# Scores and weighing of a windowed attention in eight array tiles, as two separate bursts

**Trace summary.** How to read it: one execution, slowest core, us unless ns; L and a number is a source line. 1 busy time by engine, 2 the same in 40 slices (tenths; PEclk the granted TensorE clock), 3 DMA queues, 4 the chain that set the end, 5 groups by cost and what they waited for, 6 DMA issues and landing times. The chain is left out here.

```text
span 7321.9 us, 158672 instructions
## 1 busy us (share of the span) xinstructions
PE 6728.4 (92%) x55494; PEld 3927.1 (54%) x55494; DVE 4934.4 (67%) x10360; ACT 4003.5 (55%) x7175; POOL 3192.8 (44%) x1555
## 2 busy tenths in 40 slices
PE   7999999989989989999699999999999999999998
PEld 3444444444444444444366666666666666666665
DVE  5666666666633346555477777777777777777776
ACT  3454445544523324444466666666666666666665
POOL 1101110111000001111477777777777777777775
PEclk9999999999989979999799999999999999999999
DMA  0000000000000000000112222222222222122122
GB/s 33 4 1 1 4 1 1 4 1 1 1 24 0 0 9 1 1 1 1 41 44 46 59 50 44 44 65 44 44 62 46 45 60 50 43 44 66 43 46 56
DMA packets 334456, 206.79 MB, mean 28 GB/s; under 512 B 240521, under 2 KB 268849, under 8 KB 333249
## 3 DMA queue, kind: packets, MB, share of 16 engines
q1 hardware_dynamic: 333632, 196.17, 11.3%
HBM read 39.70 MB, written 2.10 MB: 6 GB/s over the span
## 5 line engine op out<-in xcount | busy, mean ns | idle before, releaser
L1617 POOL TENSOR_TENSOR D_roped<-D_by_cos,D_by_sin 128x1024 f32<-128x1024 f32 x388 | 919.7, 2370 | 845.9 <-DVE D_by_sin L1927 845.9
L1619 POOL TENSOR_TENSOR D_rnorm<-D_norm_c,const_minus_half 128x16 f32<-128x16 f32 x388 | 1134.8, 2925 | 0.0
L488 DVE TENSOR_REDUCE A_att_part_max<-A_psum 128x1 f32<-128x512 f32 x1024 | 660.7, 686 | 192.2 <-PE A_psum L372 192.0
L1623 POOL TENSOR_TENSOR D_roped<-D_roped,D_rnorm 128x1024 f32<-128x1024 f32 x388 | 738.4, 1903 | 55.7
L1878 ACT ACTIVATE D_probs<-D_probs 128x512 f32<-128x512 f32 x384 | 241.8, 630 | 939.1 <-DVE D_probs L1953 934.3
L478 POOL TENSOR_TENSOR A_att_inverse_wide<-A_att_inverse,A_att_one 128x512 f32<-128x512 f32 x64 | 66.6, 1040 | 1529.6 <-DVE A_att_inverse L499 1529.6
L381 PEld LDWEIGHTS A_psum<-const_ident,A_att_probs 128*128 128x128 f32 x4096 | 442.2, 142 | 428.9 <-issue 258.5
L1932 DVE TENSOR_REDUCE D_norm<-D_square 128x8 f32<-128x512 f32 x776 | 527.8, 680 | 210.7 <-ACT D_square L1864 210.7
L449 ACT ACTIVATE A_att_probs_t<-A_psum 128x512 f32<-128x512 f32 x512 | 305.0, 596 | 579.5 <-PE A_psum L381 579.5
L446 ACT ACTIVATE A_att_probs<-A_psum,A_att_neg_max 128x1024 f32<-128x1024 f32 x512 | 566.1, 1110 | 93.0 <-DVE A_att_neg_max L493 93.0
L1864 ACT ACTIVATE D_square<-D_psum 128x512 f32<-128x512 f32 x776 | 467.3, 602 | 269.2 <-DVE D_by_sin L1927 219.8
(11 more groups left out here) (262 smaller groups left out, 13806.7 us busy)
## 6 DMA issues: line engine op xcount, KB each, us to landing
D_values<-D_values SPq DMA_DIRECT2D x1544, 64.0 KB, 2.0
D_k_t<-D_k_t SPq DMA_DIRECT2D x386, 64.0 KB, 2.3
D_x_chunk<-D_xb SPq DMA_DIRECT2D x98, 128.0 KB, 2.6
D_x_tile<-D_xa SPq DMA_DIRECT2D x390, 32.0 KB, 1.9
D_table<-local_rotary SPq DMA_DIRECT2D x14, 640.0 KB, 6.3
B_w<-gated_w SPq DMA_DIRECT2D x2, 2048.0 KB, 10.6
D_q_w<-local_qkv SPq DMA_DIRECT2D x7, 512.0 KB, 3.6
D_k_w<-local_qkv SPq DMA_DIRECT2D x7, 512.0 KB, 5.3
```

The source lines that it names most:

```text
L488: dve.tensor_reduce(self.part_max[:, h, c:c + 1], self.scores[h][:, c * CH:(c + 1) * CH], AX.X, ALU.max).then_inc(self.part_maxed, 1)
L1617: pool.tensor_tensor(roped[:, which, :], by_cos[:, which, :], by_sin[:, which, :], ALU.add).then_inc(cos_sin_added, 1)
L1619: pool.tensor_tensor(rnorm[:, which, :], norm2_c[:, which, :], consts["minus_half"][:, 0:H], ALU.pow).then_inc(rnorm_made, 1)
L1623: pool.tensor_tensor(heads, heads, rnorm[:, which, :].unsqueeze(2).to_broadcast([P, H, DH]), ALU.mult).then_inc(qk_normed, 1)
```

**Old kernel.**

- median of 3 executions: 7323.25 us (7322.42 to 7333.04)
- profiled execution: 7323.65 us, its span 7321.9 us
- PE busy: 6728.4 us (92%)
- PEld busy: 3927.1 us (54%)
- DVE busy: 4934.4 us (67%)
- ACT busy: 4003.5 us (55%)
- POOL busy: 3192.8 us (44%)
- mean granted clock of PE: 0.973 of full speed

**Computes.**

```python
def local_attention(q, k, v):
    b, h, n, d = q.shape
    w = WINDOW                      # 32
    nw = n // w
    bq, bk, bv = (a.reshape(b, h, nw, w, d) for a in (q, k, v))
    bk2, bv2 = look(bk), look(bv)   # each window with the one before it: 64 keys
    ...
    sim = jnp.einsum('bhwie,bhwje->bhwij', bq, bk2) * QK_SCALE
    sim = jnp.where(mask, -jnp.finfo(sim.dtype).max, sim)
    attn = jax.nn.softmax(sim, -1)
    out = jnp.einsum('bhwij,bhwje->bhwie', attn, bv2)
    return out.reshape(b, h, n, d)
```

**Modification.**

- Each product of two heads becomes two products: stationary 64 x 32, moving 64 x 64, on the 64 rows of its head. Four windows times two heads stand in eight tiles of the array. The zero blocks of keys and values are gone, so ACT fills each by one copy over 128 partitions in place of two over 64, and a bank now holds one head of each of the eight pairs (probs, outs and sums are laid out to match).
- A tile now begins with masks and its scores; the values' and queries' projections follow, and then comes the weighing of the tile before. The banks and the orders of ACT and DVE are dealt out anew: ACT squares keys' projections last, DVE takes the weighed banks after the queries' rotary products, and the feed-forward's gates follow W.
- Values have four places in place of two, and the inverted sums two in place of one.

The diff, cut to its core:

```diff
@@ -1402,12 +1402,14 @@
         q_t = sb("q_t", [P, 2, GROUPS, P])
-        k_t = sb("k_t", [P, 2, GROUPS, 2 * KEYS])
-        values = sb("values", [P, 2, 4, 2, GROUPS, DH])
-        neg_max, sums, inverse = sb("neg_max", [P, H]), sb("sums", [P, H]), sb("inverse", [P, H])
-        probs, probs_t = sb("probs", [P, S]), sb("probs_t", [P, GROUPS, P])
-        outs, outs_t = sb("outs", [P, S]), sb("outs_t", [P, 8, P])
+        k_t = sb("k_t", [P, 2, GROUPS, KEYS + WIN])
+        values = sb("values", [P, 4, 4, GROUPS, DH])
+        neg_max, sums, inverse = sb("neg_max", [P, 2, GROUPS]), sb("sums", [P, 2, GROUPS]), sb("inverse", [P, 2, 2, GROUPS])
+        probs, probs_t = sb("probs", [P, GROUPS, 2, DH]), sb("probs_t", [P, GROUPS, P])
+        outs, outs_t = sb("outs", [P, GROUPS, 2, DH]), sb("outs_t", [P, 8, P])
         x_chunk, xn, sq, xc = sb("x_chunk", [P, CH]), sb("xn", [P, CH]), sb("sq", [P, CH]), sb("xc", [P, CH])
@@ -1433,29 +1436,31 @@
         HEADS = [M0, M1, E0, E1]
-        ORDER = [[V0, V1, Q0, Q1, O0, O1, QT0, QT1, K0, K1, KT0, KT1, PT0, PT1, W],
-                 [V0, V1, Q0, Q1, O0, O1, QT0, QT1, K0, K1, CENTER, KT0, KT1, PT0, PT1, W, VAR],
-                 [V0, V1, Q0, Q1, O0, O1, SPREAD, QT0, QT1, K0, K1, KT0, KT1, G0, U0, G1, U1, G2, U2, PT0, PT1, W],
-                 [V0, V1, Q0, Q1, O0, O1, QT0, QT1, K0, K1, KT0, KT1, DOWN, PT0, PT1, W]]
-        BANK = {M0: 0, M1: 1, E0: 2, E1: 3, V0: 4, V1: 5, Q0: 6, Q1: 7, O0: 2, O1: 3, QT0: 4, QT1: 5, K0: 0, K1: 1, KT0: 2, KT1: 3,
-                PT0: 4, PT1: 5, W: 6}
-        BANKS = [BANK, {**BANK, CENTER: 6, W: 7, VAR: 6},
-                 {**BANK, SPREAD: 0, K0: 1, K1: 6, G0: 7, U0: 4, G1: 5, U1: 2, G2: 3, U2: 6, PT0: 7, PT1: 5, W: 4},
-                 {**BANK, DOWN: 6, W: 7}]
-        ACT_ORDER = [[V0, V1, O0, Q0, O1, QT0, Q1, QT1, KT0, K0, KT1, K1, PT0, PT1],
-                     [V0, V1, O0, Q0, O1, QT0, Q1, QT1, CENTER, KT0, K0, KT1, K1, PT0, PT1],
-                     [V0, V1, O0, Q0, O1, QT0, Q1, QT1, KT0, K0, KT1, K1, G0, G1, G2, PT0, PT1],
-                     [V0, V1, O0, Q0, O1, QT0, Q1, QT1, KT0, K0, KT1, K1, PT0, PT1]]
+        FLOW = [[M0, M1, V0, V1, Q0, Q1, E0, E1, QT0, QT1, K0, K1, KT0, KT1, O0, O1, PT0, PT1, W],
+                [M0, M1, V0, V1, Q0, Q1, E0, E1, QT0, QT1, K0, K1, KT0, KT1, O0, O1, PT0, PT1, CENTER, W, VAR],
+                [M0, M1, V0, V1, Q0, Q1, E0, E1, QT0, QT1, K0, K1, KT0, KT1, SPREAD, O0, O1, PT0, PT1, W, G0, U0, G1, U1, G2, U2],
+                [M0, M1, V0, V1, Q0, Q1, E0, E1, QT0, QT1, K0, K1, KT0, KT1, DOWN, O0, O1, PT0, PT1, W]]
+        ORDER = [[v for v in flow if v not in HEADS] for flow in FLOW]
+        BANK = {M0: 0, M1: 1, V0: 2, V1: 3, Q0: 4, Q1: 5, E0: 6, E1: 7, QT0: 2, QT1: 3, K0: 0, K1: 1, KT0: 2, KT1: 3, O0: 4, O1: 5,
+                PT0: 6, PT1: 7, W: 2}
+        BANKS = [BANK, {**BANK, CENTER: 4, VAR: 3},
+                 {**BANK, SPREAD: 4, O0: 5, O1: 2, W: 3, G0: 4, U0: 5, G1: 2, U1: 6, G2: 7, U2: 3},
+                 {**BANK, DOWN: 4, O0: 5, O1: 2, W: 3}]
+        ACT_ORDER = [[V0, V1, QT0, Q0, QT1, Q1, KT0, KT1, O0, O1, PT0, K0, PT1, K1],
+                     [V0, V1, QT0, Q0, QT1, Q1, KT0, KT1, O0, O1, PT0, K0, PT1, CENTER, K1],
+                     [V0, V1, QT0, Q0, QT1, Q1, KT0, KT1, O0, O1, PT0, K0, PT1, K1, G0, G1, G2],
+                     [V0, V1, QT0, Q0, QT1, Q1, KT0, KT1, O0, O1, PT0, K0, PT1, K1]]
+        EXP_AT, BIAS_AT = [V1, QT0], PT0
         DVE_ORDER = [[Q0, Q1, K0, K1, W],
                      [Q0, Q1, K0, K1, W, VAR],
-                     [Q0, Q1, SPREAD, K0, K1, U0, U1, U2, W],
+                     [Q0, Q1, SPREAD, K0, K1, W, U0, U1, U2],
                      [Q0, Q1, K0, K1, DOWN, W]]
         LAST = [O0, O1, W, CENTER, VAR, SPREAD, G0, U0, G1, U1, G2, U2, DOWN]
-        LAST_BANK = {E0: 2, E1: 3, O0: 4, O1: 5, W: 6, CENTER: 7, VAR: 0, SPREAD: 1, G0: 2, U0: 3, G1: 4, U1: 5, G2: 6, U2: 7, DOWN: 0}
+        LAST_BANK = {E0: 6, E1: 7, O0: 4, O1: 5, W: 2, CENTER: 3, VAR: 0, SPREAD: 1, G0: 2, U0: 3, G1: 4, U1: 5, G2: 6, U2: 7, DOWN: 0}
         TAKERS = {"unit": ORDER, "act": ACT_ORDER, "dve": DVE_ORDER}
@@ -1551,17 +1559,16 @@
                 for h in range(2):
-                    rows = slice(h * DH, (h + 1) * DH)
-                    sp.dma_start(k_t[rows, 1 - p, :, h * KEYS:h * KEYS + WIN], k_t[rows, p, :, bass.ds(h * KEYS + P + ends * (1 - 2 * h) * KEYS, WIN)]).then_inc(keys_staged, 16)
+                    sp.dma_start(k_t[rows[h], 1 - p, :, 0:WIN], k_t[rows[h], p, :, bass.ds(P + ends * WIN, WIN)]).then_inc(keys_staged, 16)
                     low, high = slice(h * DH, h * DH + WIN), slice(h * DH + WIN, (h + 1) * DH)
-                    sp.dma_start(values[low, to, 0, h, :, :], values[high, 1 - to, 3, h, :, :]).then_inc(values_staged, 16)
-                    sp.dma_start(values[high, to, 0, h, :, :], values[low, to, 1, h, :, :]).then_inc(values_staged, 16)
-                    sp.dma_start(values[low, to, 2, h, :, :], values[high, to, 1, h, :, :]).then_inc(values_staged, 16)
-                    sp.dma_start(values[high, to, 2, h, :, :], values[low, to, 3, h, :, :]).then_inc(values_staged, 16)
+                    sp.dma_start(values[low, to, 0, :, :], values[high, (to - 1) % VALUES, 3, :, :]).then_inc(values_staged, 16)
+                    sp.dma_start(values[high, to, 0, :, :], values[low, to, 1, :, :]).then_inc(values_staged, 16)
+                    sp.dma_start(values[low, to, 2, :, :], values[high, to, 1, :, :]).then_inc(values_staged, 16)
+                    sp.dma_start(values[high, to, 2, :, :], values[low, to, 3, :, :]).then_inc(values_staged, 16)
@@ -1658,6 +1665,11 @@
+            def turn_pairs(src, bank):
+                for m in range(4):
+                    mm = pe.transpose(psum[:, bank, m * P:(m + 1) * P], src[:, m, :, :].rearrange("p h d -> p (h d)"), consts["ident"])
+                mm.then_inc(unit, 1)
             def turn_queries_or_keys(u, m, bank):
@@ -1678,29 +1690,30 @@
-            def make_scores(half, p):
-                for g in range(half * HALF, (half + 1) * HALF):
-                    at = (g % HALF) * P
+            def make_scores(p):
+                for g in range(GROUPS):
                     for w in range(4):
-                        keys = k_t[:, p, g, :].rearrange("p (h k) -> p h k", k=KEYS)[:, :, WIN * w:WIN * w + DH]
-                        mm = pe.matmul(score(half)[windows[w], at:at + P], q_t[:, p, g, windows[w]], keys, start=False, stop=(g % HALF == HALF - 1))
-                mm.then_inc(scored, 1)
+                        for h in range(2):
+                            mm = pe.matmul(score(h)[windows[w], g * DH:(g + 1) * DH], q_t[rows[h], p, g, windows[w]],
+                                           k_t[rows[h], p, g, WIN * w:WIN * w + DH], start=False, stop=(g == GROUPS - 1))
+                            if g == GROUPS - 1 and w == 3:
+                                mm.then_inc(scored, 1)
                 half = (PT0, PT1).index(u)
-                pe.wait_ge(exped, 2 * n + half + 1)
-                turn_unit(probs[:, half * CH:(half + 1) * CH], bank)
+                pe.wait_ge(exped, 2 * n + 2)
+                turn_pairs(probs[:, half * HALF:(half + 1) * HALF, :, :], bank)
-                for half in range(2):
-                    for g in range(half * HALF, (half + 1) * HALF):
-                        at = (g % HALF) * P
-                        for w in range(4):
-                            mm = pe.matmul(weighed_bank(half)[windows[w], at:at + P], probs_t[:, g, windows[w]], values[:, p, w, :, g, :],
-                                           start=True, stop=True)
-                    mm.then_inc(weighed, 1)
+                for g in range(GROUPS):
+                    for w in range(4):
+                        for h in range(2):
+                            mm = pe.matmul(weighed_bank(h)[windows[w], g * DH:(g + 1) * DH], probs_t[rows[h], g, windows[w]],
+                                           values[rows[h], p, w, g, :], start=True, stop=True)
+                            if g == GROUPS - 1 and w == 3:
+                                mm.then_inc(weighed, 1)
@@ -1772,18 +1785,22 @@
                             bank_free(g, q, v)
+                        pe.wait_ge(keys_staged, 32 * (n + 1))
+                        pe.wait_ge(values_staged, 128 * (n + 1))
+                        pe.wait_ge(act_took, count("act", g - (q == 0), (q - 1) % 4, KT1))
                         put_masks(4 * in_batch(u) + q)
-                        pe.wait_ge(act_took, count("act", g - (q == 0), (q - 1) % 4, PT1))
-                        pe.wait_ge(values_staged, 128 * (n + 1))
-                        for v in (E0, E1):
+                        make_scores(p)
+                        for v in FLOW[q]:
+                            bank = BANKS[q][v]
+                            if v == E0:
+                                weigh((n_in_layer(u, q) - 1) % VALUES)
+                            if v in HEADS:
```

(102 more changed lines are left out.)

**Predicted.** PE was taken as the bound of stage D; of 8 + 3.4 us a chunk saved on it, some 6 remain after returned waits, times 48 chunks 290 us, to about 7035. Likeliest was 7050 us, range 6920 to 7400.

**Outcome.** The kernel now needs 3.3% less time.

The changed kernel took 7081.85 us (median of 4, 7070.15 to 7093.11) against 7322.84 us, a ratio of 0.9668 with a 95% interval of 0.9649 to 0.9687: 241 us less.

What follows compares the result with a forecast made beforehand.

Steps and rivals of the forecast that it cites:

- PE bounds stage D before: In a four-tile chunk of stage D, PE is busy 72.25 of 77 us, against 61.06 for DVE and 52.01 for ACT.
- Each burst (all products of the scores, or of the weighing, of one tile) falls from 2.0 to about 1.0 us, 8 us of PE a chunk: Scores and weighing: if all eight tiles overlap, 128 half-width records take about 1.0 us and PE loses 8 us a chunk.
- ACT's 2.3 us a tile are off the path: Copies on ACT: four over 128 partitions replace eight over 64, at 0.584 us each, 2.3 us a tile less, off the path.
- The waits before masks and weighing, 3.4 us a chunk, mostly go: PE's waits of 85.0 and 59.6 us over 171 tiles should mostly go, as PT1's copy no longer directly precedes the weighing.
- DVE gives 8 to 10 us of waits a chunk back: DVE keeps 61 us a chunk; waits for masks and scores and at gates return 8 to 10 us, chunk 70 to 71.
- The strongest way to the other side, bursts that double in length: Scores and weighing bound by issue or loads: at 30 ns a record, bursts of 3.8 us, near 7880; at 25 ns, 7620.
- If bursts only keep their length, 7180: Scores and weighing: if pairs merely pace at today's burst length, only the waits go, giving about 7180 us.

**Why the prediction was right, and where it was wrong.**

The forecast was 7050 us, from 6920 to 7400; the kernel took 7081.85 us. The direction and the size were right; of the terms of the sum several were not, and their errors cancelled. A chunk of four tiles was to lose 8 us of PE's busy time and 3.4 us of waits and to get some 5 us of waits back; it lost 1.4 us of busy time and 3.6 us of idle time, 5.0 in all against a forecast of some 6. That the time came within 0.5% of the forecast is luck in good part.

The main cause of the measured outcome is that PE no longer waits for ACT. Before the change it stood 190 us of a 3000 us stretch behind ACT's squares, feed-forward input and transposed probabilities; after it, 15 us. Two parts of the change do this together: ACT fills values and keys with one copy of 593 ns each where it needed two (12.6 us of ACT a tile before, 10.0 after), and the order puts other work between ACT's results and their use. With the order and the copies changed but the products of scores and weighing in their old four array tiles the kernel took 7152.64 us: 170 of 241 us. With the copies alone split again it took 7300.29 us, so 218 us hang on them. With half of the copies left out of the kernel before it took 7233.57 us, 89 us less. The shares do not add up, as each part pays only where the others let it; the order alone was not run.

- *PE bounds stage D before*: right, and it still does. It is busy 97% of the stretch after (2920.67 of 3000 us).
- *Each burst (all products of the scores, or of the weighing, of one tile) falls from 2.0 to about 1.0 us, 8 us of PE a chunk*: this step failed. That eight array tiles overlap was right, since records step every 11.1 to 12.5 ns where they stepped every 29 to 31 ns; but the bursts came to 1.55 and 1.67 us. The two bursts themselves got 3.1 us a chunk shorter, and PE's busy time fell by only 1.4 us (4 x 0.35): other products got longer, the output projection from 1.95 to 2.03 us a tile, the values' from 1.94 to 2.02, the transposes of queries and keys from 2.07 to 2.14; why is not shown. The term was mis-sized because it scaled with the moving columns alone. Halving these once more brought the step only from 11.1 to 9.5 ns, and halving the stationary columns only to 10.6 ns. Against the form with four array tiles the short bursts save 0.58 us of busy time a tile and give 0.25 us back as idle time, 0.14 us of it in stops inside the scores; they are worth 71 us.
- *ACT's 2.3 us a tile are off the path*: this step failed too. The size was right (12.58 - 10.04 = 2.5 us a tile), the place was wrong. The prediction quoted the waits of masks and weighing, whose named releaser was ACT, and yet put ACT's time off the path, with ACT busy for only 52 of 77 us. With the copies alone split again 218 of the 241 us were gone. That share of busy time did not show that ACT was late.
- *The waits before masks and weighing, 3.4 us a chunk, mostly go*: mostly right. They fell from 134.3 us over 158 tiles to 45.8 us over 169, from 3.4 to 1.1 us a chunk. Another 1.7 us a chunk, the gates' wait for the feed-forward's input, went as well and was not in the sum.
- *DVE gives 8 to 10 us of waits a chunk back*: wrong in what it meant for the time. DVE does wait for the scores, 217.3 us over 169 tiles or 5.1 us a chunk, and 3.2 us for ACT's squares, but PE is idle only 1.9 us a chunk and waits for DVE for 1.2 us in 3000 us, so DVE does not set the cycle. The chunk came to the 71 us that this step gave, but because PE's busy time stayed at 69 us.
- *The strongest way to the other side, bursts that double in length*: it did not happen in this order. No run shows, for products of this size, the 25 ns a record that its 7620 stands on; they step every 11.1 to 12.5 ns. With the two bursts one right behind the other the kernel took 7776.97 us, between the 7620 and 7880 of that rival, though by stops of 2.0 us a tile and not by a slower step: outside the stops the records start 11.1 ns (scores) and 10.3 ns (weighing) apart on average.
- *If bursts only keep their length, 7180*: with them in four array tiles the kernel took 7152.64 us.

**What to carry to other kernels.**

Where a wait of the bounding engine names another engine, ask whether that engine's time is on the path, even if its busy share is low: ACT was busy for 52 of 77 us here, and relieving and reordering it was worth 170 us, while shortening the bounding engine's own products was worth 71 us. Many small products on separate tiles of the array can shorten less than their columns say: here the bursts fell from 2.0 to 1.55 and 1.67 us where the columns alone gave 1.0. Time two such bursts one behind the other before putting them so: it cost 695 us here. For a stop without a named releaser, compare its end with the packets of the instruction queue: here all 186 at scores and weighing ended 1.2 to 1.7 us after one had landed. A sum whose terms were only checked as a sum can hold two errors; take a part out alone to see which term was real.

**What the runs showed of the hardware that was not expected.**

- PE stops inside a long run of short products. With the weighing right before the scores, 256 records of products in a row, it stopped once in every tile, 2.0 us on average, with DVE and ACT idle and the DMA engines nearly so (0.02) in the stop of the timeline above. All 159 stops of 0.1 us or more at scores and weighing there, and all 27 of the changed kernel, ended 1.2 to 1.7 us after a packet of the instruction queue had landed (10.93 MB in 667 packets in each of the two programs, 16.4 KB each). With other projections between the bursts the stops at the scores fell to 0.15 us a tile, and with 64 long records in place of 128 short ones to 0.01 us.
- After one such stop of 2.33 us, in which the granted clock was 1.00, it was 0.54 and then 0.50 over the next projection, which took 3.55 us in place of 1.94. Over 3000 us it was 0.97 in that kernel and 0.99 in the changed one.
- The products with 64 x 32 stationary and 64 moving columns step every 11.1 ns, and with 32 moving columns every 9.5 ns, each with a weight load of its own.
- One ACT copy of values with 512 elements a partition took about as long over 64 partitions (584 ns) as over 128 (593 ns).
